# Recommender tower: the first half's grams in a row, its layers between the second half's turns, taller pair strips, weights in one transfer

## The chip, the cores and the metric

The kernel runs on the 8 cores of one Trainium2 chip. Every core takes an eighth of the batch of 2048 samples, 256 samples, and runs the same program; no core talks to another. The metric is the device time in microseconds of the slowest core.

## The reference

Each sample has a dense vector `x` of 128 values and 26 ids, one for each of 26 tables of rows of 128 values. The 26 rows looked up and `x` make 27 features. The reference takes the inner products of all pairs of features (351) and feeds `[x, pairs, x]` through three layers:

```
e = stack([tbl_f[ids[:, f]] for f in range(26)])           # 2048 x 26 x 128
sd = einsum('bfd,bd->bf', e, x)                            # 26 products with x
ss = einsum('bfd,bgd->bfg', e, e)                          # of these the 325 pairs f < g
z = concat([x, sd, ss[f < g]]); h = concat([z, x])         # 607 columns
h = relu(h @ W_top1 + b_top1)                              # 607 x 512
h = relu(h @ W_top2 + b_top2)                              # 512 x 256
y = h @ W_top3                                             # 256 x 1
```

## The kernel before, in words

The 256 samples of a core form two halves of 128, `s = 0` and `s = 1`. The features are brought to `ET`, features in columns, with the 128 dimensions on the partitions. They come in two ways.

Ten small tables (of 1000 rows each) are loaded whole (`small_raw`, lines 239 to 251, on the queue of SP, the sync engine) and looked up on TensorE for both halves at once: VectorE and ScalarE make one-hot matrices of the ids and split each table into a high and a low part (`high_part`, `low_part`), TensorE multiplies (`look_up_part`, line 524) and ScalarE copies the result into `ET` (`looked_up_out`, line 393).

The 16 other tables are gathered: GpSimd issues 32 indirect transfers of 128 rows each (line 286), 16 for each half, with a filler `memset` as a pause after each (line 290). The 16 rows of a half form groups 0 to 4 of 4, 4, 4, 3 and 1 gathers. TensorE turns each group (`turn(s, g)`, line 535: it waits for the group's rows and for a free one of two PSUM slots), and ScalarE copies it into `ET` (`turned_out`, line 400).

When `ET` is full for a half, `grams(s, g)` (line 552) multiplies four samples at a time with themselves, four blocks of eight matmuls for each half; a matmul in fp32 shows as two records. Block n waits for the copies of block n - 2, as there are two PSUM slots. VectorE (line 334) and ScalarE (line 407) copy each block to `gram`, which lies over the tables that are no longer needed: 26 partitions by 26 columns by 256 samples, so that an element of 128 samples of one pair is 512 bytes.

The pairs must lie on partitions for layer 1. A strip of n rows and m columns of `gram` is moved by one transfer into n times m partitions of a chunk of `z` (line 267 on SP's queue, and line 424 on ScalarE's for two strips of the second half). There are four strips, and each is a chunk: `STRIPS` in line 66, of 4, 5, 7 and 10 rows, with 104, 110, 119 and 100 pairs (some doubled, with zero weights).

`layer_1_dense` (line 559) starts the sums of layer 1 with the product of `x` and the sum of two blocks of weights, which VectorE adds (line 354). `layer_1` (line 567) adds the four chunks, each after its own semaphore `z_in`; VectorE makes `h1` (line 337). `layer_2` (line 577) and `layer_3` (line 584) follow, with a relu by ScalarE (line 411) and one by VectorE, and a copy of `y` (line 416).

The order of the work on each engine is written out by hand, at the end of each engine's block. TensorE's is, from line 599: lookups 1 to 7 with turns (0, 0) to (0, 2) among them, lookups 8 and 9 with turn (0, 3) between their parts, turns (0, 4) and (1, 0), grams (0, 0) and (0, 1), turn (1, 1), gram (0, 2), turn (1, 2), gram (0, 3), dense layer 1 of the first half, turn (1, 3), a quarter of the other dense layer 1, turn (1, 4), the rest of it, the four grams of the second half, and then all layers of the first half and all layers of the second. ScalarE's list (lines 427 to 483) and VectorE's (348 to 360) have the matching order. SP issues the weights in seven transfers (lines 252 to 258) behind the small tables, then waits for the copies of each half's grams and issues the strips.

## Time and profile before

| what | us |
|---|---|
| median of 3 runs (lowest, highest) | 86.8 (86.7, 87.1) |
| profiled execution, its own time | 86.91 |
| its span on the slowest core, core 5 | 85.1 |
| spans of the eight cores | 83.2 to 85.1 |
| TensorE busy, of the span | 67.6 (79%) |
| GpSimd busy | 48.4 (57%) |
| ScalarE busy | 39.7 (47%) |
| VectorE busy | 38.7 (45%) |

The span runs from the first to the last instruction of a core; the time of the execution also holds what lies around it. A busy share is an average over stages with different limits: the gathers run until 58 us, and TensorE's last stretch follows. In the rows, PE is TensorE, PEld its weight loads, DVE VectorE, ACT ScalarE, POOL GpSimd, SP the sync engine; a q behind the name is the engine's DMA queue. PEclk is the granted clock of TensorE as a share of 2.4 GHz, so 0.50 is 1.2 GHz.

### The profile page before, as it was taken

The page shows a single profiled execution, that of the slowest core. Times are in us where ns is not written, and L with a number is a line of the kernel's source. Part 1 is how long each engine was busy: PE and PEld are TensorE (multiplying, and loading weights), DVE is VectorE, ACT ScalarE, POOL GpSimd, SP SyncE. Part 2 cuts the span into 40 slices and gives each one's busy share as a digit, 9 for nine tenths or more (in the row PEclk, how much of TensorE's full clock was granted, in tenths as well). Part 3 has the DMA queues.
Part 4 walks back from the last instruction along what each step waited for, and adds up shares of the span by engine and source line. Part 5 has one row for each costly group of instructions (what it writes and reads, how often), then busy time and mean ns, then how long its engine had stood idle before and what let it go on. Part 6 is the DMA issues. An engine that isn't in the chain of part 4 may idle for free.

```text
span 85.1 us, 1265 instructions; the slowest of 8 cores (83.2 to 85.1 us)
## 1 busy us (share of the span) xinstructions
PE 67.6 (79%) x471; PEld 61.5 (72%) x471; DVE 38.7 (45%) x81; ACT 39.7 (47%) x66; POOL 48.4 (57%) x73
## 2 busy tenths in 40 slices
PE   6919999978998697029999460599999999799790
PEld 4707789968997595029989450599899999769760
DVE  1399948999999999200003330003005430510510
ACT  6795439899999972004473460043405430000011
POOL 4578888888888789788787887885000000000000
...
GB/s 12 134 281 207 200 358 166 360 221 221 210 245 65 162 297 252 335 317 90 62 39 31 62 31 39 54 31 62 9 36 66 1 0 23 54 27 0 0 8 0
DMA packets 5599, 10.14 MB, mean 119 GB/s; under 512 B 1397, under 2 KB 2904, under 8 KB 5592
## 3 DMA queue, kind: packets, MB, share of 16 engines
...
q10 hardware_dynamic: 225, 0.11, 0.6%
...
q14 instruction: 3, 0.02, 0.2%
HBM read 9.60 MB, written 0.00 MB: 113 GB/s over the span
## 4 chain that ended last, share of the span: by engine, by line
POOL 49%; PE 30%; issue 9%; DMA 5%; DVE 2%; ACT 2%
POOL rows L286 36%; POOL pause L290 12%; PE ps_gram L552 12%; PE ps_acc L567 9%; DMA rows<-tbl,ids_sb 3%; PE ps_gram L577 3%; PE ps_turn L577 2%; DMA ids_sb<-ids 2%; PE ps_acc L559 2%; DVE h L337 2%; PE ps_turn L535 2%; ACT ET L400 1%; PE ps_gram L584 1%; ACT y L416 0%
## 5 line engine op out<-in xcount | busy, mean ns | idle before, releaser
L286 POOL DMA_INDIRECT rows<-tbl,ids_sb x32 | 35.6, 1111 | 10.0 <-POOL pause L290 8.4
L524 PE MATMUL ps_acc<-one_hot_vector,parts 128*128 128x256 f32 x128 | 19.1, 307 | 1.4 <-DVE parts L327 1.1
L334 DVE COPY small_raw<-ps_gram 26x208 f32<-26x208 f32 x16 | 5.8, 364 | 29.2 <-PE ps_gram L552 29.0
L524 PEld LDWEIGHTS ps_acc<-one_hot_vector,parts 128*128 128x128 f32 x128 | 17.5, 208 | 2.2 <-DVE parts L327 1.5
L552 PE MATMUL ps_gram<-ET 128*122 128x104 f32 x128 | 16.0, 287 | 0.1
L552 PEld LDWEIGHTS ps_gram<-ET 128*122 128x122 f32 x128 | 15.6, 205 | 0.6 <-ACT ET L400 0.3
L322 DVE TENSOR_SCALAR one_hot_vector<-ids_off 128x512 fp32r<-128x512 f16 x32 | 15.7, 559 | 0.0
L400 ACT ACTIVATE ET<-ps_turn 128x512 f32<-128x512 f32 (+2 forms) x10 | 9.0, 916 | 13.4 <-PE ps_turn L535 13.4
L535 PE MATMUL ps_turn<-ident,rows 128*128 128x128 f32 x32 | 6.5, 333 | 10.0 <-DMA rows<-tbl,ids_sb 10.0
L535 PEld LDWEIGHTS ps_turn<-ident,rows 128*128 128x128 f32 x32 | 4.7, 174 | 10.6 <-issue 9.7
L290 POOL MEMSET pause<- 128x256 f32 x32 | 11.9, 372 | 0.0
L327 DVE TENSOR_TENSOR parts<-small_raw,parts 128x1024 fp32r<-128x1024 f32 x9 | 10.8, 1215 | 1.7 <-ACT parts L369 1.6
L369 ACT ACTIVATE parts<-small_raw 128x1024 fp32r<-128x1024 f32 x9 | 9.5, 1070 | 4.1 <-DMA small_raw<-small 4.1
L407 ACT ACTIVATE small_raw<-ps_gram 26x208 f32<-26x208 f32 x16 | 5.4, 337 | 9.9 <-PE ps_gram L552 9.7
L501 PE MATMUL ps_acc<-one_hot_first,small_raw 128*128 128x256 f32 x16 | 6.6, 602 | 1.9 <-DMA small_raw<-small 1.9
L567 PE MATMUL ps_acc<-z,w_pairs 104*128 104x128 f32 (+3 forms) x64 | 7.6, 277 | 0.0
L501 PEld LDWEIGHTS ps_acc<-one_hot_first,small_raw 128*128 128x128 f32 x16 | 5.0, 321 | 3.4 <-DMA small_raw<-small 2.2
L567 PEld LDWEIGHTS ps_acc<-z,w_pairs 104*128 104x128 f32 (+3 forms) x64 | 7.3, 192 | 0.2 <-issue 0.2
L393 ACT ACTIVATE ET<-ps_acc 128x256 f32<-128x256 f32 x10 | 6.4, 638 | 2.3 <-PE ps_acc L524 2.3
L337 DVE TENSOR_SCALAR h<-ps_acc,b_sb 128x128 f32<-128x128 f32 x8 | 2.3, 344 | 7.1 <-PE ps_acc L567 7.1
L411 ACT ACTIVATE h<-ps_gram,b_sb 128x128 f32<-128x128 f32 x1 | 0.4, 367 | 6.8 <-PE ps_gram L577 6.8
L375 ACT ACTIVATE one_hot_scalar<-ids_off,minus_chunk 128x256 fp32r<-128x256 f16 x8 | 3.4, 494 | 0.0
...
## 6 DMA issues: line engine op xcount, KB each, us to landing
...
rows<-tbl,ids_sb POOLq DMA_INDIRECT x32, 4.4
...
```

The costliest lines, as they stand in the source:

```text
L286: pool.indirect_dma_start(out=rows[:, s, n, :], out_offset=None, in_=tables[f], in_offset=bass.IndirectOffsetOnAxis(ap=ids_sb[:, s, n:n + ...
L290: pool.memset(pause[:, :], 0.0).then_inc(paused, 1)
L322: dve.tensor_scalar(one_hot_vector[:, k % PAIR_SLOTS, :, c, :], ids_off[:, t:t + 2, :], float(c), None, ALU.is_equal).then_inc(one_hot_vec ...
L327: dve.tensor_tensor(parts[:, (t - 1) % PART_SLOTS, 1, :], small_raw[:, t, :], parts[:, (t - 1) % PART_SLOTS, 0, :], ALU.subtract).then_inc ...
L369: act.activation(parts[:, (t - 1) % PART_SLOTS, 0, :], small_raw[:, t, :], ACT.Copy).then_inc(part_hi, 1)
L393: act.activation(by_sample(ET[:, :, :, :, 1 + t]), in_samples(ps_acc[:, t % 2, 0:B]), ACT.Copy).then_inc(look_out, 1)
L400: act.activation(ET[:, s, :, :, f:f + k].rearrange("d q r f -> d f r q"), ps_turn[:, n % TURN_SLOTS, 0:k, :].rearrange("d f (r q) -> d f r ...
L501: last = pe.matmul(ps_acc[:, 0, 0:B], small_raw[:, 0, c * D:(c + 1) * D], one_hot_first[:, c, :], start=(c == 0), stop=(c == CHUNKS - 1))
L524: last = pe.matmul(ps_acc[:, t % 2, 0:B], parts[:, (t - 1) % PART_SLOTS, part, c * D:(c + 1) * D], one_hot, start=(c + part == 0), stop=(p ...
L535: last = pe.transpose(ps_turn[:, n % TURN_SLOTS, k, :], rows[:, s, GROUP_STARTS[g] + k, :], ident[:, :])
L552: last = pe.matmul(ps_gram[0:GRAM_ROWS, n % GRAM_SLOTS * PER + q, 0:QUAD * COLS], rows_used, quad[:, :, 1:FEATURES], start=True, stop=True)
L567: last = pe.matmul(layer_1_bank(s, m), w1_pairs[0:k, c, m * P:(m + 1) * P], z[0:k, c, s * P:(s + 1) * P], start=False, stop=(c == PAIR_CHU ...
```

## The change

TensorE's order: turns (0, 3) and (0, 4) follow the last lookup, then come the four grams of the first half in a row, turn (1, 0), both dense layers 1, turn (1, 1), layer 1 of the first half, turn (1, 2), layers 2 and 3 of the first half, turns (1, 3) and (1, 4), the grams of the second half, and its three layers. ScalarE and VectorE get the matching orders; the copy of `y` is made for each half. Layer 2 of the first half uses another PSUM bank, so the second gram block of the second half waits for the first half's `y`. The pairs form five strips in four chunks: 16 rows by 8 columns twice, a chunk of 16 by 2 and 8 by 8, and 10 by 10. All weights and biases are laid out by the host as one array of 128 x 4104 and loaded in one transfer, which SP issues once the first half's gathers have landed.

```diff
...
-STRIPS = [(0, 4, 1, 26), (4, 5, 5, 22), (9, 7, 10, 17), (16, 10, 17, 10)]
-PAIR_CHUNKS = len(STRIPS)
-BY_ACT = (1, 3)
-CHUNK_ROWS = [n * m for _, n, _, m in STRIPS]
+CHUNK_STRIPS = [[(0, 16, 9, 8)], [(0, 16, 17, 8)], [(0, 16, 25, 2), (0, 8, 1, 8)], [(16, 10, 17, 10)]]
+PAIR_CHUNKS = len(CHUNK_STRIPS)
+BY_ACT = (1, 2)
+CHUNK_ROWS = [sum(n * m for _, n, _, m in strips) for strips in CHUNK_STRIPS]
 assert max(CHUNK_ROWS) <= P
-assert all(any(i0 <= i < i0 + n and j0 <= j < j0 + m for i0, n, j0, m in STRIPS)
-           for i in range(FEATURES) for j in range(i + 1, FEATURES))
+
+
+def strip_rows(c):
+
+    at = 0
+    for i0, n, j0, m in CHUNK_STRIPS[c]:
+        yield at, i0, n, j0, m
+        at += n * m
 H1, H2 = 512, 256
 L1_BLOCKS = H1 // P
...
     return full.reshape(P, CHUNKS * D)
-def build(nc, x_t, ids, small, tables, w1, b1, w2, b2, w3, out):
+W_PAIRS_AT = 0
+W_DENSE_AT = PAIR_CHUNKS * H1
+W_AGAIN_AT = W_DENSE_AT + H1
+W2_AT = W_AGAIN_AT + H1
+W3_AT = W2_AT + L1_BLOCKS * H2
+B1_AT = W3_AT + L2_BLOCKS
+B2_AT = B1_AT + L1_BLOCKS
+W_COLS = B2_AT + L2_BLOCKS
+
+
+def lay_out_weights(w1, b1, w2, b2, w3):
+
+    by_part = [lay_out_w1(w1).transpose(1, 0, 2).reshape(P, (PAIR_CHUNKS + 2) * H1),
+               w2.reshape(L1_BLOCKS, P, H2).transpose(1, 0, 2).reshape(P, L1_BLOCKS * H2),
+               w3.reshape(L2_BLOCKS, P).T, b1.reshape(L1_BLOCKS, P).T, b2.reshape(L2_BLOCKS, P).T]
+    return np.concatenate(by_part, axis=1)
+
+
+def build(nc, x_t, ids, small, tables, weights, out):
     with ExitStack() as ctx:
         def sb(name, shape, dt=F32):
             return ctx.enter_context(nc.sbuf_tensor(name, shape, dt))
...
         rows = sb("rows", [P, SUBS, GATHERS, D])
         ET = sb("ET", [P, SUBS, QUADS, QUAD, FPAD])
         z = sb("z", [P, PAIR_CHUNKS, B])
-        w1_pairs = sb("w1_pairs", [P, PAIR_CHUNKS, H1])
-        w1_dense = sb("w1_dense", [P, H1])
-        w1_again = sb("w1_again", [P, H1])
-        w2_sb = sb("w2_sb", [P, L1_BLOCKS, H2])
-        w3_sb = sb("w3_sb", [P, L2_BLOCKS])
-        b1_sb = sb("b1_sb", [P, L1_BLOCKS])
-        b2_sb = sb("b2_sb", [P, L2_BLOCKS])
+        w_all = sb("w_all", [P, W_COLS])
+        w1_pairs = w_all[:, W_PAIRS_AT:W_DENSE_AT].rearrange("p (c n) -> p c n", c=PAIR_CHUNKS)
+        w1_dense = w_all[:, W_DENSE_AT:W_AGAIN_AT]
+        w1_again = w_all[:, W_AGAIN_AT:W2_AT]
+        w2_sb = w_all[:, W2_AT:W3_AT].rearrange("p (c n) -> p c n", c=L1_BLOCKS)
+        w3_sb = w_all[:, W3_AT:B1_AT]
+        b1_sb = w_all[:, B1_AT:B2_AT]
+        b2_sb = w_all[:, B2_AT:W_COLS]
         h1 = sb("h1", [P, L1_BLOCKS, B])
         h2 = sb("h2", [P, L2_BLOCKS, B])
         y = sb("y", [1, B])
...
         z_in = [[sem(f"z_in{s}_{c}") for c in range(PAIR_CHUNKS)] for s in range(SUBS)]
+        Z_LOADS = [len(strips) for strips in CHUNK_STRIPS]
...
             return ps_acc[:, s, m * P:(m + 1) * P]
         def layer_2_bank(s, m):
-            return ps_turn[:, m, 0, :] if s == 0 else ps_gram[:, m * GROUP, :]
+            return ps_gram[:, m * GROUP, :]
         def layer_3_bank(s):
             return ps_gram[0:1, PER + s, :]
...
                 sp.dma_start(small_raw[:, t, :], small[t, :, :]).then_inc(small_in[t], 16)
                 if t == 1:
                     sp.dma_start(x_sb[:, :], x_t).then_inc(x_in, 16)
-            sp.dma_start(w1_dense[:, :], w1[PAIR_CHUNKS, :, :]).then_inc(w_dense_in, 16)
-            sp.dma_start(w1_again[:, :], w1[PAIR_CHUNKS + 1, :, :]).then_inc(w_dense_in, 16)
-            sp.dma_start(w1_pairs[:, :, :], w1[0:PAIR_CHUNKS, :, :].rearrange("c p n -> p c n")).then_inc(w_in, 16)
-            sp.dma_start(w2_sb[:, :, :], w2.rearrange("(c p) n -> p c n", p=P)).then_inc(w_in, 16)
-            sp.dma_start(w3_sb[:, :], w3).then_inc(w_in, 16)
-            sp.dma_start(b1_sb[:, :], b1).then_inc(w_in, 16)
-            sp.dma_start(b2_sb[:, :], b2).then_inc(w_in, 16)
+            sp.wait_ge(rows_in[0][GROUPS - 1], 16 * GROUP_SIZES[GROUPS - 1])
+            sp.dma_start(w_all[:, :], weights).then_inc(w_in, 16)
             for s in range(SUBS):
                 sp.wait_ge(gram_out_act, 2 * GRAMS * (s + 1))
                 sp.wait_ge(gram_out_dve, 2 * GRAMS * (s + 1))
                 b = slice(s * P, (s + 1) * P)
-                for c, (i0, n, j0, m) in enumerate(STRIPS):
+                for c in range(PAIR_CHUNKS):
                     if s == 1 and c in BY_ACT:
                         continue
-                    sp.dma_start(z[0:n * m, c, b], gram[i0:i0 + n, j0 - 1:j0 - 1 + m, b]).then_inc(z_in[s][c], 16)
-
-            sp.wait_ge(y_done, 1)
+                    for at, i0, n, j0, m in strip_rows(c):
+                        sp.dma_start(z[at:at + n * m, c, b], gram[i0:i0 + n, j0 - 1:j0 - 1 + m, b]).then_inc(z_in[s][c], 16)
+
+            sp.wait_ge(y_done, SUBS)
             sp.dma_start(out.rearrange("b o -> o b"), y[:, :]).then_inc(y_out, 16)
             sp.wait_ge(y_out, 16)
...
                 one_hots(k)
                 for t in pair + (BY_SCALAR,) * (pair[1] == BY_SCALAR - 1):
                     low_part(t)
-            dve.wait_ge(w_dense_in, 32)
-            dve.tensor_tensor(w1_dense[:, :], w1_dense[:, :], w1_again[:, :], ALU.add).then_inc(w1_summed, 1)
-            gram_out(0)
-            dve.wait_ge(w_in, 16 * W_LOADS)
-            gram_out(1)
             for s in range(SUBS):
+                gram_out(s)
+                if s == 0:
+                    dve.wait_ge(w_in, 16)
+                    dve.tensor_tensor(w1_dense[:, :], w1_dense[:, :], w1_again[:, :], ALU.add).then_inc(w1_summed, 1)
                 layer_1_out(s)
                 layer_2_out(s)
...
                 act.activation(h2[:, 0, s * P:(s + 1) * P], layer_2_bank(s, 0), ACT.Relu,
                                bias=b2_sb[:, 0:1]).then_inc(h2_out_act, 1)
-            def layer_3_out():
-                act.wait_ge(layer_3_done, SUBS)
-                act.activation(y[:, :].rearrange("o (s b) -> o s b", s=SUBS), ps_gram[0:1, PER:PER + SUBS, :],
-                               ACT.Copy).then_inc(y_done, 1)
+            def layer_3_out(s):
+                act.wait_ge(layer_3_done, s + 1)
+                act.activation(y[:, s * P:(s + 1) * P], layer_3_bank(s), ACT.Copy).then_inc(y_done, 1)
             def strips_out():
                 act.wait_ge(gram_out_act, 2 * GRAMS * SUBS)
                 act.wait_ge(gram_out_dve, 2 * GRAMS * SUBS)
                 for c in BY_ACT:
-                    i0, n, j0, m = STRIPS[c]
-                    act.dma_start(z[0:n * m, c, P:2 * P], gram[i0:i0 + n, j0 - 1:j0 - 1 + m, P:2 * P]).then_inc(z_in[1][c], 16)
+                    for at, i0, n, j0, m in strip_rows(c):
+                        act.dma_start(z[at:at + n * m, c, P:2 * P],
+                                      gram[i0:i0 + n, j0 - 1:j0 - 1 + m, P:2 * P]).then_inc(z_in[1][c], 16)
             act.wait_ge(zero_col_done, 1)
...
             turned_out(0, 2)
             high_part(9)
             looked_up_out(7)
-            turned_out(0, 3)
             looked_up_out(8)
             looked_up_out(9)
+            turned_out(0, 3)
             turned_out(0, 4)
+            for g in range(GRAMS):
+                gram_out(0, g)
             turned_out(1, 0)
-            gram_out(0, 0)
-            gram_out(0, 1)
             turned_out(1, 1)
-            gram_out(0, 2)
             turned_out(1, 2)
-            gram_out(0, 3)
+            act.wait_ge(w_in, 16)
+            layer_2_out(0)
+            layer_3_out(0)
             turned_out(1, 3)
             turned_out(1, 4)
             for g in range(GRAMS):
                 gram_out(1, g)
             strips_out()
-            act.wait_ge(w_in, 16 * W_LOADS)
-            layer_2_out(0)
             layer_2_out(1)
-            layer_3_out()
+            layer_3_out(1)
         @block.tensor
         def _(pe):
...
                     pe.wait_ge(look_out, OH)
                 if g == 0:
                     pe.wait_ge(turn_out, GROUPS * (s + 1))
+                if (s, g) == (1, 1):
+                    pe.wait_ge(y_done, 1)
                 if n >= GRAM_SLOTS:
                     pe.wait_ge(gram_out_dve, 2 * (n + 1 - GRAM_SLOTS))
                     pe.wait_ge(gram_out_act, 2 * (n + 1 - GRAM_SLOTS))
...
             def layer_1(s):
                 for c in range(PAIR_CHUNKS):
-                    pe.wait_ge(z_in[s][c], 16)
+                    pe.wait_ge(z_in[s][c], 16 * Z_LOADS[c])
                     k = CHUNK_ROWS[c]
                     for m in range(L1_BLOCKS):
                         last = pe.matmul(layer_1_bank(s, m), w1_pairs[0:k, c, m * P:(m + 1) * P],
...
             for part in range(2):
                 for t in (OH - 2, OH - 1):
                     look_up_part(t, part)
-                if part == 0:
-                    turn(0, GROUPS - 2)
-            turn(0, GROUPS - 1)
+            turn(0, 3)
+            turn(0, 4)
+            for g in range(GRAMS):
+                grams(0, g)
             turn(1, 0)
-            grams(0, 0)
-            grams(0, 1)
+            pe.wait_ge(w1_summed, 1)
+            for s in range(SUBS):
+                layer_1_dense(s)
             turn(1, 1)
-            grams(0, 2)
+            layer_1(0)
             turn(1, 2)
-            grams(0, 3)
-            pe.wait_ge(w1_summed, 1)
-            layer_1_dense(0)
+            pe.wait_ge(gram_out_act, 2 * GRAMS)
+            pe.wait_ge(gram_out_dve, 2 * GRAMS)
+            layer_2(0)
+            layer_3(0)
             turn(1, 3)
-            layer_1_dense(1, range(0, 1))
             turn(1, 4)
-            layer_1_dense(1, range(1, L1_BLOCKS))
             for g in range(GRAMS):
                 grams(1, g)
-            pe.wait_ge(w_in, 16 * W_LOADS)
-            layer_1(0)
-            pe.wait_ge(turn_out, GROUPS * SUBS)
-            layer_2(0)
+            layer_1(1)
             pe.wait_ge(gram_out_act, 2 * GRAMS * SUBS)
             pe.wait_ge(gram_out_dve, 2 * GRAMS * SUBS)
-            layer_3(0)
-            layer_1(1)
             layer_2(1)
             layer_3(1)
```

## Rows read from the trace of the kernel before

**Rows 1.** Cores of the profiled execution: span and mean granted clock.

```profile
core 1: 84.9 us, clock 0.920
...
core 5: 85.1 us, clock 0.920
...
core 7: 84.9 us, clock 0.920
```

**Rows 2.** Chain that ended last, core 5, by time: start us, us, what.

```profile
51.51 2.58 DMA rows<-tbl,ids_sb
...
61.79 7.07 PE ps_gram L552 x64
...
68.86 3.61 PE ps_acc L567 x32
...
75.88 3.78 PE ps_acc L567 x32
...
83.11 0.37 ACT y L416
```

**Rows 3.** Timeline of core 5, gathers and turns: start us, us, then the instruction.

```profile
31.74 1.96 POOL L286 DMA_INDIRECT rows<-tbl,ids_sb  x1 [0.27 <-POOL pause L290]
...
42.59 0.42 ACT L400 ACTIVATE ET<-ps_turn 128x128 f32<-128x128 f32 x1
...
54.22 1.09 PE L535 MATMUL ps_turn<-ident,rows 128*128 128x128 f32 x4 [3.92 <-DMA rows<-tbl,ids_sb]
...
56.15 0.95 POOL L286 DMA_INDIRECT rows<-tbl,ids_sb  x1 [0.27 <-POOL pause L290]
...
57.70 0.95 POOL L286 DMA_INDIRECT rows<-tbl,ids_sb  x1 [0.27 <-POOL pause L290]
...
60.71 0.27 PE L535 MATMUL ps_turn<-ident,rows 128*128 128x128 f32 x1
```

**Rows 4.** Timeline of core 5, the same matmuls at both clocks.

```profile
48.45 1.85 PE L552 MATMUL ps_gram<-ET 128*122 128x104 f32 x16
...
55.10 3.48 PE L552 MATMUL ps_gram<-ET 128*122 128x104 f32 x16
...
58.37 1.95 PE L559 MATMUL ps_acc<-x_sb,w_dense 128*128 128x128 f32 x8
...
68.70 3.76 PE L567 MATMUL ps_acc<-z,w_pairs 104*128 104x128 f32 x32
```

**Rows 5.** Stretches of core 5, then three of core 2 (columns in the first line).

```profile
core 5: us, PE busy (x) PEld busy (x) DVE busy (x) ACT busy (x) POOL busy (x), PEclk, DMA share, GB/s
33.75:37.80 4.05, 0.00 (x0) 0.00 (x0) 0.87 (x2) 0.00 (x0) 3.24 (x6) 0.81 1.03 331
50.35:53.30 2.95, 0.00 (x0) 0.00 (x0) 0.72 (x2) 0.67 (x2) 2.41 (x5) 1.00 0.14 38
53.45:60.10 6.65, 5.88 (x28) 5.91 (x29) 0.73 (x2) 1.72 (x3) 4.71 (x8) 0.50 0.15 40
61.80:83.40 21.60, 20.02 (x168) 18.32 (x168) 5.87 (x18) 3.73 (x11) 0.00 (x0) 1.00 0.11 21
...
35.25:39.70 4.45, 2.54 (x20) 2.34 (x20) 0.00 (x0) 1.57 (x3) 3.63 (x7) 1.00 0.29 83
45.00:46.60 1.60, 0.00 (x0) 0.00 (x0) 0.54 (x2) 0.49 (x2) 1.33 (x3) 1.00 0.15 41
46.65:50.00 3.35, 3.05 (x15) 3.08 (x16) 0.00 (x0) 1.04 (x1) 2.81 (x6) 0.50 0.15 39
```

**Rows 6.** The second half's strips, core 5: timeline, then two stretches.

```profile
68.90 0.76 DVE L334 COPY small_raw<-ps_gram 26x208 f32<-26x208 f32 x2 [0.95 <-PE ps_gram L552]
...
69.75 2.40 ACTq L424 DMA_DIRECT2D z<-small_raw  x2
...
70.50:71.00 0.50, 0.50 (x7) 0.50 (x6) 0.00 (x0) 0.00 (x0) 0.00 (x0) 1.00 0.00 0
71.00:76.30 5.30, 4.63 (x38) 3.83 (x37) 1.48 (x5) 0.37 (x1) 0.00 (x0) 1.00 0.23 42
```

25 lines of the change are left out of this document (12 added, 13 removed).

## The prediction

> **What bounds the kernel now.** I read the table of cores first: core 5 is the slowest (85.1 us) and cores 1 and 7 are within 0.2 us of it [rows 1], so what any of the late cores loses, the kernel loses. Its profiled execution took 86.91 us, 1.8 us more than its span; the three runs have a median of 86.8 us, so the sum below is made against 86.9 and compared with 86.8.
>
> Then the chain that ended last, in order of time [rows 2]. Up to 51.5 us it is GpSimd issuing gathers one after another; the reader is to see that nothing of TensorE is on it until the rows of the second half arrive. After 61.8 us it is a plain row of TensorE work: 64 gram records (7.07 us), layer 1 of the first half (3.61), its layers 2 and 3, layer 1 of the second half (3.78), and so on to the copy of y, which ends at 83.48. Two facts follow. Before 61.8 the end is set by the gathers, and TensorE has idle time; after it the first half's three layers, from 68.86 to 75.88, are 7.0 us of work that needs nothing from the second half. They stand there as cover: the strips of the second half travel under them.
>
> The timeline of turns and gathers [rows 3] gives the clock of the gathers. Group (1, 2) ends with the gather issued at 51.51 and is turned at 54.22, 2.71 us after issue began, after an idle wait of 3.92 us. The gathers that close groups (1, 3) and (1, 4) are issued at 56.15 and 57.70, so by the same 2.7 us they can be turned at 58.9 and 60.4. The turn of (1, 4) really ran at 60.71, late by 0.3, as TensorE was in dense layer 1.
>
> Last, the granted clock [rows 4, 5]. The same eight gram matmuls (16 records) cost 1.85 us at 2.4 GHz and 3.48 at 1.2; layer 1 costs 3.76 us for 32 records at 2.4 GHz, and 8 records of the same 128-column kind cost 1.95 at 1.2. Half clock doubles TensorE's work. On core 5 TensorE is idle from 33.75 to 37.80, and the clock falls on the way (its mean is 0.81). It is idle again from 50.35, the clock is full to 53.3, and then 0.50 from 53.45 to 60.1, though TensorE is busy for 5.88 of these 6.65 us. Core 2 shows that less is enough: an idle stretch of 1.60 us (45.0 to 46.6) is followed by 3.35 us at 0.50, while from 35.25 to 39.70 the clock stays full though TensorE is idle for 1.9 of the 4.45 us. Today these losses are cheap: what ran slowly up to 60.1 was waiting for gathers anyway, and everything from 61.8 to 83.4 ran at full clock.
>
> **The change, part by part.**
>
> 1. *The first half's grams in a row.* The turn of (0, 3) moves behind the last lookups, and the four gram blocks follow that of (0, 4) instead of standing between turns of the second half. The last gather of that half is issued from 31.74 to 33.70 [rows 3]; its rows are there at about 35.5. Today the turn of (0, 3) stands ahead of 16 lookup records and holds TensorE idle from 33.75 to 37.8 [rows 5]; without it these records end at about 36. The two turns and ScalarE's four copies behind them end near 38, so the grams run from 38 to 45 instead of 43 to 58.6. GpSimd's chain isn't touched: it waits for nothing that moves. The turn of (1, 0) goes behind the grams, where its rows have long landed. Gain at the end by itself: nothing.
>
> 2. *Weights in one transfer, behind the first half's gathers.* 128 x 4104 x 4 bytes = 2.1 MB. While weights moved before, the queues carried 331 GB/s [rows 5], which makes 6.3 us; with gathers among them some 7.5. From an issue near 35.5 it ends at 44 to 45. Who waits: VectorE only after the first half's gram copies (45.8), TensorE through the w1 sum for dense layer 1 (46.5), ScalarE before layer 2 of the first half (56). The bounds are 43 and 47; the cover reaches to about 48. SP issues nothing else meanwhile, as the strips go out at 45.9. Cost: nothing. The w1 sum on VectorE moves by 12 us and may hold one gather issue up by 0.2 us, as it does where it is now.
>
> 3. *Layers of the first half between the turns.* Strips go out at 45.9; those of the second half take 6.6 us from issue to last byte now (69.75 to 76.3 [rows 6]), so all have landed by 52.5. Dense layer 1 of both halves from 46.5, the turn of (1, 1), layer 1 of the first half from 49.3 to 53.3, the turn of (1, 2) at 54.2, layer 2 and 3 to about 57.5. The wait for y in front of the second gram block of the second half is met long before. On ScalarE the copies of h2 and y of the first half now stand ahead of those of (1, 3) and (1, 4), and VectorE's relus of the first half ahead of its gram copies; all wait for a layer that is done before 58.9, when (1, 3) can first be turned. The part takes 7.0 us from the tail and puts it under the gathers. TensorE then is free when (1, 4) lands: turn 60.4 to 60.7, copy 0.42 as for the (0, 4) group [rows 3], grams from about 61.2 instead of 61.79: -0.6 us.
>
> 4. *The tail without its cover.* The grams end at 68.3, and their last copies 0.8 later (now 68.86 and 69.66 [rows 2, 6]): 69.1. Strips are issued at once. First bytes come 1.3 us after the issue: issued at 69.75, no DMA byte before 71.0 [rows 6]. The first strip's 128 packets end 0.6 us later, so layer 1 can start at 71.5, an idle stretch of about 3.2 us. ScalarE now issues three strips, at 1.2 us each by its two now (2.40 us); the third starts at 71.5 and has landed near 73.8. The third chunk waits for it, and two chunks of 0.94 follow: layer 1 ends at 75.7 (now 79.66). The rest is as now, 3.8 us less 0.1 for a copy of half the length: y at 79.4 instead of 83.48. Together with part 3 that is **-4.1 us**: 82.8 us at full clock.
>
> 5. *The strips' shape.* 433 packets become 452, and 4 transfers a half become 5. What the trace shows: four strips of 4, 5, 7 and 10 rows took 5.3 us (71.0 to 76.3) at a mean DMA share of 0.23 [rows 6], that is, few of the 16 engines worked. The bounds are 5.3 us (the rows don't matter) and 0.7 us (216 KB at 331 GB/s). I take half of the upper one, about 2.6 us, since strips of 8 to 16 rows are at least twice as tall for most packets; the issues of part 4 then bind. The Trainium skill ("DMA: Bandwidth & Descriptors", on why a DMA increments its semaphore by 16) says that a transfer from SP or ScalarE runs on the largest number of engines up to 16 that divides the slowest dimension of both sides. By it the fullest engine had 26 + 22 + 17 + 10 = 75 packets and now gets 8 + 8 + 2 + 8 + 10 = 36; the share of 0.23 agrees. The rows per chunk (104 to 119 of 128) don't change a matmul's time.
>
> 6. *The clock.* Here the change gives back. Before the grams TensorE has layer 3 until 57.5 and then only a turn at 58.9 (0.5 us) and one at 60.4 (0.3): of the 3.7 us to 61.2 it is idle for 2.9. In the tail it is idle for 3.2. Both are longer than the 1.60 us that cooled core 2, and both long idle stretches of core 5 ended at half clock. The low stretches seen last 3.3 us (core 2) to nearly 7 (53.4 to 60.1). In the grams a low stretch costs 1.7 us per 8 matmuls: between 1.7 and 2.9 us. In the tail it runs 3 to 6 us past the restart of layer 1, half of which is loss: 1.4 to 2.9 us. On one core it is luck which of them fall, but the kernel is as slow as its unluckiest late core, and three of eight lie within 0.2 us of the slowest. For that core I take 2.3 + 2.3 = **+4.6 us**. A sentence of the Trainium skill speaks against this change as well ("TensorE: Matmul & The Clock Gate", Part 4 on transposes): transposes don't count as busy the same way, so the two turns would not hold the clock; no run here isolates that.
>
> Sum: 86.9 - 0.6 - 3.5 + 4.6 = **87.4 us**, against a median of 86.8.
>
> **Rivals.**
>
> *The clock costs only one low stretch on the late cores* (faster). For it: core 2 held full clock with 1.9 us of idleness in 4.45, and the turns lie inside the gap at 58 to 61. Against it: the tail's 3.2 us is bare. Price 1.2 to 2.9: 84.0 to 85.7 us, middle 84.9. It decides where half clock costs less than 4.1 us in all. Chance 0.30.
>
> *No loss of clock*: 82.8 us. Both idle stretches of more than 2.9 us in rows 5 speak against it. 0.06.
>
> *The first half's layers come late* (weights, strips, or half clock under layer 1, which then takes 7.8 us instead of 3.8). Layer 3 would end near 61, the turn of (1, 3) waits behind it, and the grams start near 63, 1.8 us later than planned; TensorE would be warm then, so the tail alone costs 2.3: 86.9 - 4.1 + 1.8 + 2.3 = 86.9 us. Chance 0.10.
>
> *The strips don't travel faster*, so the change doesn't do what it says there: bytes from 70.4 to 75.6, last chunk from 76, +1.4: 88.8 us with the clock's loss. Against it stands the low DMA share. 0.08.
>
> **How the numbers follow.** My forecast, two low stretches, has 0.46 and spreads from 86.0 to 88.6. A measurement of this kernel tells about 0.5% (0.43 us) from no change. Faster than that: 0.28 of the first rival, 0.06 of the second, 0.03 of the forecast, 0.01 of the third: 0.38. Within it: 0.11 + 0.02 + 0.03 = 0.16. Slower: 0.32 + 0.06 + 0.08 = 0.46. The range from 84.0 to 88.8 leaves out the case without loss, the low edge of the first rival and the top of the last. Cases of both signs hold most of the chance; the forecast's own range is 86.0 to 88.6.
>
> **What would show it.** Right: grams of the second half start near 61.2; a granted clock of 0.5 within 1.5 us of it and again around layer 1 of the second half, on at least one of the late cores; TensorE idle for about 3.2 us before that layer; strips issued near 46, layer 3 of the first half done near 57.5; DMA bytes of the second half's strips over in 3.5 us. Wrong: full clock from 58 us to the end on the slowest core, a wait for weights in front of the sum, a turn of (1, 3) held up by layer 3, or gathers that end later than 60.4.

## The result, and the profile after

| | kernel before | changed kernel |
|---|---|---|
| median (lowest, highest) | 86.9 us (86.7, 87.1) | 88.65 us (88.04, 89.25) |
| profiled execution, its own time | 86.91 | 88.61 |
| spans of the eight cores | 83.2 to 85.1 | 83.8 to 86.8 |

The change makes the kernel slower: ratio of times 1.020, 95% interval 1.011 to 1.029. The forecast was 87.4 us with a range of 84.0 to 88.8; the sign is right and the size 1.2 us short. A second measurement, beside other runs of before (median 86.76), gave 88.08 us, ratio 1.018 (1.014 to 1.021). Some executions fall into a slower state, which the medians include and the ratios leave out, so where the two don't agree the ratio counts.

The table of cores of the changed kernel (before: [rows 1]) shows that the slowest core is also the one with the lowest clock, where core 5 of before had 0.920.

```profile
core 5: 86.4 us, clock 0.921
...
core 7: 86.8 us, clock 0.882
```

The chain that ended last, on core 7 (start us, us, what), answers to [rows 2].

```profile
61.28 9.91 PE ps_gram L577 x64
...
72.05 2.68 DMA z<-small_raw
...
74.77 6.71 PE ps_acc L592 x32
...
84.93 0.27 ACT y L440
```

The 64 gram records of the second half start 0.51 us earlier than before (61.28, was 61.79): the turn of (1, 4) runs at 60.36 instead of 60.71, and its copy takes 0.40 us instead of 1.06, as it no longer holds that of (1, 3). But they last 9.91 us, not 7.07. Then the chain holds a transfer that was not on it before: 2.68 us of strips. Layer 1 of the second half, the same 32 records, takes 6.71 us instead of 3.78. The account closes: -0.51 (start), -7.02 (the first half's layers, 68.86 to 75.88, are gone), +2.84 (grams), +3.58 (from the grams' end at 71.19 to layer 1 at 74.77), +2.93 (layer 1), -0.10 (the rest) is +1.72, and y ends at 85.20 instead of 83.48.

The timeline of core 7 (start us, us, instruction, idle before and its releaser) shows the parts of the change one by one; it answers to [rows 3, 4, 6].

```profile
34.53 0.33 SPq L282 DMA_DIRECT2D w_all<-weights  x1
...
37.33 7.04 PE L577 MATMUL ps_gram<-ET 128*122 128x104 f32 x64 [1.21 <-ACT ET L424]
...
46.23 0.69 DVE L382 TENSOR_TENSOR w_all<-w_all 128x512 f32<-128x512 f32 x1 [1.06 <-DMA w_all<-weights]
...
57.33 0.89 PE L609 MATMUL ps_gram<-h,w_all 128*1 128x128 f32 x4
...
59.31 0.52 PE L558 MATMUL ps_turn<-ident,rows 128*128 128x128 f32 x3 [1.09 <-DMA rows<-tbl,ids_sb]
...
60.36 0.45 PE L558 MATMUL ps_turn<-ident,rows 128*128 128x128 f32 x1 [0.53 <-DMA rows<-tbl,ids_sb]
...
72.06 2.53 ACTq L447 DMA_DIRECT2D z<-small_raw  x3
74.77 6.70 PE L592 MATMUL ps_acc<-z,w_all 128*128 128x128 f32 x32 [3.60 <-DMA z<-small_raw]
```

The reader is to see four things. The first half's grams do run in a row, from 37.33. The weights have landed 11.7 us after their issue, at 46.2, and VectorE waited 1.06 us for them. Layer 3 of the first half is over at 58.2, ahead of the turn of (1, 3), which waits for nothing but its rows. And layer 1 of the second half follows an idle stretch of 3.60 us, which ends with the strips.

The stretches of core 7 (answering to [rows 5]) put the clock beside that; the column after POOL is the granted clock.

```profile
core 7: us, PE busy (x) PEld busy (x) DVE busy (x) ACT busy (x) POOL busy (x), PEclk, DMA share, GB/s
57.00:60.40 3.40, 1.64 (x12) 0.75 (x10) 0.35 (x1) 0.80 (x2) 1.63 (x4) 0.99 0.18 43
60.55:67.00 6.45, 5.97 (x29) 5.72 (x28) 0.73 (x2) 1.20 (x4) 0.00 (x0) 0.50 0.00 0
67.30:73.60 6.30, 3.88 (x37) 3.71 (x35) 2.18 (x6) 2.03 (x6) 0.00 (x0) 1.00 0.03 5
74.10:80.60 6.50, 5.83 (x27) 5.83 (x28) 0.00 (x0) 0.00 (x0) 0.00 (x0) 0.50 0.15 25
81.10:85.20 4.10, 3.12 (x24) 2.25 (x22) 1.48 (x5) 0.64 (x2) 0.00 (x0) 1.00 0.01 4
```

Two stretches of 1.2 GHz: one begins in the gap with the two turns (TensorE idle for 1.8 of the 3.4 us up to 60.4) and lies over the grams, the other begins in the tail's gap and lies over layer 1. In both TensorE is busy nearly all the time, so all of it is paid. From 61.8 to the end, core 5 of before ran at 1.00.

The same two rows on all cores, in us (7.07 and 3.76 at 2.4 GHz):

| core | 0 | 1 | 2 | 3 | 4 | 5 | 6 | 7 |
|---|---|---|---|---|---|---|---|---|
| grams, second half | 8.72 | 7.07 | 8.72 | 7.07 | 9.61 | 9.60 | 10.08 | 9.89 |
| layer 1, second half | 6.68 | 5.47 | 6.32 | 6.37 | 6.55 | 6.55 | 6.79 | 6.70 |
| lost to the clock | 4.6 | 1.7 | 4.2 | 2.6 | 5.3 | 5.3 | 6.0 | 5.8 |

Layer 1 was slow on every core, the grams on six of eight. On cores 1 and 3 layer 3 of the first half came late and the turn of (1, 3) behind it (60.7), so that the idle time before the grams was shorter.

### The profile page after: what moved, and what is told of

The parts are those of the page before. It is cut to its first block, busy times and chain, and to the rows that moved or that the text cites. A ratio compares the mean times of both kernels' runs of the same rounds, so it can differ in the third digit from the quotient of the medians.

```text
span 86.8 us, 1260 instructions; the slowest of 8 cores (83.8 to 86.8 us)
## 1 busy us (share of the span) xinstructions
PE 70.5 (81%) x471; PEld 63.8 (73%) x471; DVE 39.0 (45%) x81; ACT 39.6 (46%) x67; POOL 48.3 (56%) x73
## 4 chain that ended last, share of the span: by engine, by line
POOL 54%; PE 23%; issue 10%; DMA 8%; DVE 2%; ACT 1%; SPq 0%
POOL rows L311 40%; POOL pause L315 14%; PE ps_gram L577 11%; PE ps_acc L592 8%; DMA z<-small_raw 3%; DMA rows<-tbl,ids_sb 3%; PE ps_gram L602 2%; DMA ids_sb<-ids 2%; DVE small_raw L359 1%; DVE h L362 1%; PE ps_turn L558 1%; ACT ET L424 0%; PE ps_gram L609 0%; ACT y L440 0%; SPq L286 0%
## 5 line engine op out<-in xcount | busy, mean ns | idle before, releaser
L547 PE MATMUL ps_acc<-one_hot_vector,parts 128*128 128x256 f32 x128 | 20.0, 309 | 3.1 <-DVE parts L352 1.5
L577 PE MATMUL ps_gram<-ET 128*122 128x104 f32 x128 | 16.9, 302 | 1.7 <-ACT ET L424 1.7
L577 PEld LDWEIGHTS ps_gram<-ET 128*122 128x122 f32 x128 | 16.6, 218 | 2.2 <-issue 1.4
L592 PE MATMUL ps_acc<-z,w_all 128*128 128x128 f32 (+2 forms) x64 | 10.4, 340 | 3.6 <-DMA z<-small_raw 3.6
L592 PEld LDWEIGHTS ps_acc<-z,w_all 128*128 128x128 f32 (+2 forms) x64 | 10.2, 254 | 3.8 <-DMA z<-small_raw 3.8
L362 DVE TENSOR_SCALAR h<-ps_acc,w_all 128x128 f32<-128x128 f32 x8 | 2.3, 343 | 17.4 <-PE ps_acc L592 17.4
L558 PE MATMUL ps_turn<-ident,rows 128*128 128x128 f32 x32 | 5.7, 299 | 4.3 <-DMA rows<-tbl,ids_sb 4.3
L602 PE MATMUL ps_gram<-h,w_all 128*128 128x128 f32 x32 | 4.1, 282 | 0.6 <-DVE h L362 0.5
L524 PE MATMUL ps_acc<-one_hot_first,small_raw 128*128 128x256 f32 x16 | 4.6, 433 | 0.0
L602 PEld LDWEIGHTS ps_gram<-h,w_all 128*128 128x128 f32 x32 | 3.8, 190 | 1.0 <-issue 1.0
## 6 DMA issues: line engine op xcount, KB each, us to landing
w_all<-weights SPq DMA_DIRECT2D x1, 2052.0 KB, 11.7
```

The source lines that it names most:

```text
L547: last = pe.matmul(ps_acc[:, t % 2, 0:B], parts[:, (t - 1) % PART_SLOTS, part, c * D:(c + 1) * D], one_hot, start=(c + part == 0), stop=(p ...
L558: last = pe.transpose(ps_turn[:, n % TURN_SLOTS, k, :], rows[:, s, GROUP_STARTS[g] + k, :], ident[:, :])
L577: last = pe.matmul(ps_gram[0:GRAM_ROWS, n % GRAM_SLOTS * PER + q, 0:QUAD * COLS], rows_used, quad[:, :, 1:FEATURES], start=True, stop=True)
L592: last = pe.matmul(layer_1_bank(s, m), w1_pairs[0:k, c, m * P:(m + 1) * P], z[0:k, c, s * P:(s + 1) * P], start=False, stop=(c == PAIR_CHU ...
L602: last = pe.matmul(layer_2_bank(s, m), w2_sb[:, c, m * P:(m + 1) * P], h1[:, c, s * P:(s + 1) * P], start=(c == 0), stop=(c == L1_BLOCKS - 1))
```

## The experiments

The theory: what the change removes from the tail was cover for two things, the strips' travel and TensorE's clock; the mechanics bring 4 us, the clock takes more than that. Its rivals: the strips or the weights cost the time; or the half clock is an accident of the run and not of the idle gaps.

**The changed kernel with TensorE kept busy in both gaps.** Matmuls on constants that nobody reads fill the gap before the grams and the one before layer 1. Nothing else differs; they write over the first half's sums of layer 1 in PSUM, which VectorE has read by then.

```diff
+def warm(n):
+    for _ in range(n):
+        pe.matmul(ps_acc[:, 0, 0:B], *ones, start=True, stop=True)
...
 layer_3(0)
+warm(9)
 turn(1, 3)
+warm(4)
 turn(1, 4)
+warm(4)
 grams(1)
+warm(30)
 layer_1(1)
```

> The changed kernel with filler matmuls (bf16 ones into a spare PSUM bank, 256 columns) where TensorE waits: 9 after layer 3 of the first half, 4 after each of the turns (1, 3) and (1, 4), 30 between the second half's grams and its layer 1. Theory, the loss is the clock's: grams of the second half take 7.1 us instead of 9.9 and layer 1 of the second half 3.8 instead of 6.7, clock 1.00 from 58 us to the end, and the time falls from 88.6 to about 83 us. Rival, the loss is the uncovered wait for the strips: the fillers change nothing that matters, 87 to 89 us.

Measured: 84.41 us (83.3 to 86.03), ratio 0.970 (0.963 to 0.976) of before. Timeline of core 5, whose mean clock is 1.000:

```profile
61.12 7.07 PE L577 MATMUL ps_gram<-ET 128*122 128x104 f32 x64
...
68.03 3.52 PE L617 MATMUL ps_acc<-const-bfloat16-1.0 128*128 128x256 bf16 x30
...
69.08 3.08 ACTq L447 DMA_DIRECT2D z<-small_raw  x3
...
71.79 3.91 PE L592 MATMUL ps_acc<-z,w_all 128*128 128x128 f32 x32 [0.23 <-DMA z<-small_raw]
...
79.16 0.27 ACT L440 ACTIVATE y<-ps_gram 1x128 f32<-1x128 f32 x1 [1.35 <-PE ps_gram L609]
```

Grams and layer 1 are back at 7.07 and 3.91 us, the start of layer 1 is still 2.7 us after the issue of the strips, and y is done at 79.43. That is the forecast's sum at full clock (79.4) to 0.1 us. One edit that does no useful work takes 4.2 us off the kernel, so the half clock is what makes the change slow, and the idle gaps make the half clock.

The time is still 1.6 us above the 82.8 of that sum, and 1.4 above the 83 expected here. Seven cores span 80.1 to 81.2 us; with the 1.8 us outside the span these would give 82 to 83. Core 7 spans 82.7. Its timeline:

```profile
50.21 3.74 PE L592 MATMUL ps_acc<-z,w_all 128*128 128x128 f32 x32
...
56.86 1.13 DVE L362 TENSOR_SCALAR h<-ps_acc,w_all 128x128 f32<-128x128 f32 x4 [9.22 <-remote]
57.36 2.07 PE L602 MATMUL ps_gram<-h,w_all 128*128 128x128 f32 x16 [2.70 <-issue]
57.65 1.06 ACT L424 ACTIVATE ET<-ps_turn 128x512 f32<-128x512 f32 x1 [5.17 <-remote]
...
60.20 1.18 PE L617 MATMUL ps_acc<-const-bfloat16-1.0 128*128 128x256 bf16 x9
...
61.22 0.49 PE L558 MATMUL ps_turn<-ident,rows 128*128 128x128 f32 x3
...
62.83 7.07 PE L577 MATMUL ps_gram<-ET 128*122 128x104 f32 x64
```

Layer 1 of the first half is done at 53.95, but VectorE's relu begins at 56.86, 2.9 us later, and ScalarE's copy behind the turn of (1, 2), done at 54.66, begins at 57.65. Layers 2 and 3 shift with them, the turn of (1, 3) stands behind layer 3, and the grams start 1.7 us late (62.83 instead of 61.12 on core 5). That is the third rival's place and price (1.8 us), though not with its cause. What held both engines is open: the releaser is given as "remote", which names no instruction. The same delay of VectorE's relu, with the same releaser, stands on core 1 of the changed kernel. And the fillers have a share in the 1.7 us: once layer 3 is late, nine of them (1.18 us) stand between it and a turn whose rows have landed, and two times four stand behind. From the end of layer 3 to the grams it takes 2.6 us here and 1.6 us on core 1 of the changed kernel, which has no fillers.

**Each gap alone.** Only the 30 matmuls before layer 1:

```diff
 grams(1)
+warm(30)
 layer_1(1)
```

> Only the 30 fillers in front of the second half's layer 1. Theory: that layer takes 3.8 us on every core, the grams still meet half clock on some late core (7.1 to 9.9 us), so 85 to 86.5 us, about 2.5 us less than the changed kernel. Rival (wait for the strips alone): 88 to 89.

Only the 17 before the grams:

```diff
 layer_3(0)
+warm(9)
 turn(1, 3)
+warm(4)
 turn(1, 4)
+warm(4)
 grams(1)
```

> Only the fillers between layer 3 of the first half and the second half's grams (9, 4 and 4). Theory: grams take 7.1 us on every core, the tail still loses up to 2.9 us, so 85.5 to 86.5 us. Rival (wait for the strips alone): 88 to 89.

Measured: 86.01 us (85.52 to 93.61), ratio 0.992 (0.989 to 0.996), with the tail filled; 86.5 us (84.7 to 88.36), too scattered for a ratio, with the front filled. The first timeline is of the kernel with the tail filled, core 1, the second of that with the front filled, core 2.

```profile
61.35 9.75 PE L577 MATMUL ps_gram<-ET 128*122 128x104 f32 x64 [0.47 <-ACT ET L424]
...
74.69 3.84 PE L592 MATMUL ps_acc<-z,w_all 128*128 128x128 f32 x32 [0.22 <-DMA z<-small_raw]
```

And:

```profile
61.28 7.07 PE L577 MATMUL ps_gram<-ET 128*122 128x104 f32 x64
...
71.96 6.52 PE L592 MATMUL ps_acc<-z,w_all 128*128 128x128 f32 x32 [3.60 <-DMA z<-small_raw]
```

Each filler mends the stage behind its own gap on all eight cores and leaves the other slow: with the tail filled the grams still take 8.7 to 9.8 us on five of eight cores, with the front filled layer 1 takes 5.5 to 6.8 us on all eight. These are two causes of about the same size. The same gap doesn't always cost: with the tail filled, core 0 idles 2.8 of the 3.6 us in front of the grams and still runs them in 7.07 us. Both medians lie where they were expected, the second on the upper edge. Against 88.65 the tail's fillers are worth 2.6 us, the front's 2.1, both 4.2; against the 88.08 of the second measurement 2.1, 1.6 and 3.7. The front's value is the less certain one, as the executions of that kernel lie up to 3.7 us apart.

**Do turns hold the clock?** The forecast quotes a sentence against it beside its term for the clock, but its sum doesn't rest on that. The fillers are 32-bit turns here, 7, 3, 3 and 22 of them.

```diff
-        pe.matmul(ps_acc[:, 0, 0:B], *ones, start=True, stop=True)
+        pe.transpose(ps_acc[:, 0, 0:P], rows[:, 0, 0, :], ident[:, :])
```

> The gaps of e1 filled with 128x128 fp32 turns (7, 3, 3 and 22 of them) for about the same time, instead of matmuls. If turns hold the clock as matmuls do: about 83 us, clock 1.00 from 58 us on. If they don't count as busy in the same way: half clock around the grams and layer 1 as in the changed kernel, 87 to 89 us.

Measured: 84.86 us (83.63 to 86.88). Stretches of core 4, columns as above:

```profile
57.70:60.60 2.90, 2.39 (x19) 1.91 (x19) 0.03 (x1) 1.18 (x3) 1.07 (x2) 1.00 0.12 34
67.60:71.60 4.00, 2.81 (x26) 2.57 (x25) 0.73 (x2) 0.67 (x2) 0.00 (x0) 1.00 0.24 32
61.00:80.00 19.00, 16.00 (x138) 14.90 (x138) 4.39 (x13) 3.33 (x10) 0.00 (x0) 1.00 0.08 13
```

The clock stays at 1.00 through both gaps and to the end, though in the second gap TensorE has nothing but 22 turns (2.56 us) and then 1.21 us of waiting, and the time is that of the matmul fillers within their scatter (expected were about 83 us). On all eight cores the grams take 7.07 us and layer 1 3.84. The Trainium skill ("TensorE: Matmul & The Clock Gate", Part 4) says of a transpose that it doesn't count as busy the same way; these 32-bit transposes of 128x128 kept the clock as matmuls did, and the measurement decides.

**The old strips in the new order**, with all fillers in.

```diff
-CHUNK_STRIPS = [[(0, 16, 9, 8)], [(0, 16, 17, 8)], [(0, 16, 25, 2), (0, 8, 1, 8)], [(16, 10, 17, 10)]]
+CHUNK_STRIPS = [[(0, 4, 1, 26)], [(4, 5, 5, 22)], [(9, 7, 10, 17)], [(16, 10, 17, 10)]]
-BY_ACT = (1, 2)
+BY_ACT = (1, 3)
```

> e1 (both gaps filled, so that the clock is out of the sum) with the old four strips of 4, 5, 7 and 10 rows. Theory: the second half's strips have no cover now, so their travel counts: bytes for about 5.2 us instead of 2.6, layer 1 of the second half ends 1.4 to 2 us later against its grams, time 85.8 to 86.4 us (e1: 84.4). Rival, the shape doesn't matter: 84.4.

Measured: 89.68 us (88.69 to 90.89), no ratio; far above every expectation. Timeline of core 2, where the clock holds through the tail:

```profile
69.03 1.49 SPq L292 DMA_DIRECT2D z<-small_raw  x2
69.04 3.15 ACTq L447 DMA_DIRECT2D z<-small_raw  x2
73.20 1.16 PE L592 MATMUL ps_acc<-z,w_all 104*128 104x128 f32 x8 [1.68 <-DMA z<-small_raw]
75.10 2.94 PE L592 MATMUL ps_acc<-z,w_all 110*128 110x128 f32 x24 [0.73 <-DMA z<-small_raw]
```

The first chunk is there 4.2 us after the issue instead of 2.7, the second not before 75.1, and layer 1 ends 9.0 us after the issue (78.04) instead of 6.6 (75.70 on core 5 with the new strips). On the four cores that keep their clock in the tail, the taller strips are worth 1.9 to 2.4 us, not the 1.4 that the fourth rival gave them: it counted the bytes' end and not that each single strip is late. Then the fillers no longer reach: TensorE idles 1.68 us, and on cores 0, 4, 5 and 6 the 24 last records take 4.57 to 5.49 us, which is half clock again. Grams were late as well on several cores, up to 2.4 us on core 5. There the trace shows why: layer 1 of the first half waits 1.24 and 0.55 us for the old strips, and its last 24 records then take 4.57 us, at half clock. Layer 3 ends at 61.0, nine fillers follow, and the turn of (1, 3) runs only at 61.92. This is the third rival with its own cause.

**The new strips in the old order.** The kernel before with this part of the change alone.

```diff
-STRIPS = [(0, 4, 1, 26), (4, 5, 5, 22), (9, 7, 10, 17), (16, 10, 17, 10)]
+CHUNK_STRIPS = [[(0, 16, 9, 8)], [(0, 16, 17, 8)], [(0, 16, 25, 2), (0, 8, 1, 8)], [(16, 10, 17, 10)]]
```

> The kernel before with nothing changed but the strips (16, 16, 16 + 8, 10 rows). Theory: their bytes are over in about 3 us instead of 5.3, but layer 1 to 3 of the first half cover them: no change, 86.3 to 86.9 us. Rival, the strips were on the path of the kernel before: up to 1 us faster.

Measured: 87.28 us (86.13 to 88.08), ratio 0.999 (0.991 to 1.006); the median lies above the range expected, the ratio says no change. Stretches of core 4 after the issue of the strips at 68.0, columns as above:

```profile
69.00:70.00 1.00, 1.00 (x11) 1.00 (x10) 0.00 (x0) 0.00 (x0) 0.00 (x0) 1.00 0.45 64
70.00:71.00 1.00, 0.73 (x7) 0.54 (x5) 0.23 (x1) 0.00 (x0) 0.00 (x0) 1.00 0.74 120
71.00:72.00 1.00, 0.73 (x6) 0.76 (x7) 0.90 (x4) 0.00 (x0) 0.00 (x0) 1.00 0.24 47
```

The bytes travel in about 2.5 us at shares up to 0.74, where they took 5.3 us at 0.23 [rows 6]. So the shape does what it says, and it is worth nothing as long as cover stands in front of the strips. By the rule that the prediction takes from the Trainium skill ("DMA: Bandwidth & Descriptors", on why a DMA increments its semaphore by 16), how many engines a transfer runs on, the fullest engine has an estimated 36 packets instead of 75. The trace agrees: 2.5 against 5.3 us is nearly the same ratio.

**The weights earlier.** The changed kernel with all fillers; SP no longer waits for the first half's gathers before the one large transfer.

```diff
-sp.wait_ge(rows_in[0][GROUPS - 1], 16 * GROUP_SIZES[GROUPS - 1])
 sp.dma_start(w_all[:, :], weights).then_inc(w_in, 16)
```

> e1 with the one weights transfer issued right behind the small tables, without the wait for the first half's gathers. Theory: the rows of group (0, 3) land late again, the first half's grams start near 41 us instead of 37.5, its strips and layers shift by the same 3 to 4 us, layer 3 of the first half ends near 61 and holds the turn of (1, 3): 85.5 to 87 us. Rival, the wait is idle talk since the gathers of the second half set the end: 84.4 as e1.

Measured: 86.58 us (85.72 to 86.83), ratio 0.996 (0.989 to 1.002), as expected and 2.2 us over the same kernel with the wait. Timeline of core 0:

```profile
34.56 1.09 PE L557 MATMUL ps_turn<-ident,rows 128*128 128x128 f32 x4 [6.97 <-DMA rows<-tbl,ids_sb]
...
44.51 7.04 PE L576 MATMUL ps_gram<-ET 128*122 128x104 f32 x64 [1.20 <-ACT ET L423]
...
63.65 0.49 PE L557 MATMUL ps_turn<-ident,rows 128*128 128x128 f32 x3
```

The gathered rows of the first half come late behind the weights, TensorE waits 6.97 us for them, its grams run 7 us later than in the changed kernel, and the turn of (1, 3) comes at 63.65 instead of 59.3. The wait in the change is worth its place.

**The weights alone.** The kernel before with the one transfer behind the first half's gathers; the w1 sum moves behind the third gram copy, as it must not stand before the transfer has landed.

```diff
+sp.wait_ge(rows_in[0][GROUPS - 1], 16 * GROUP_SIZES[GROUPS - 1])
+sp.dma_start(w_all[:, :], weights).then_inc(w_in, 16)
...
+gram_out(0, range(0, 3))
+dve.wait_ge(w_in, 16)
...
+gram_out(0, range(3, GRAMS))
```

> The kernel before with nothing changed but the weights: one transfer, issued when the first half's gathers have landed (VectorE adds the two blocks of w1 before its last gram copy of the first half). Theory: rows of group (0, 3) land earlier, TensorE's idle wait of 4 us near 34 goes, the first half's grams start some 4 us earlier, and the end doesn't move, as the second half's gathers set it: 86.3 to 87.0 us. Rival, the weights' place is worth something by itself: more than 0.5 us either way.

Measured: 90.39 us (89.8 to 91.66), ratio 1.040 (1.036 to 1.044). The theory missed: the end does move. The rival, more than 0.5 us either way, held, but gave no size. Timeline of core 6:

```profile
36.92 0.33 SPq L270 DMA_DIRECT2D w_all<-weights  x1
...
47.31 1.08 PE L547 MATMUL ps_turn<-ident,rows 128*128 128x128 f32 x4 [9.97 <-DMA rows<-tbl,ids_sb]
...
58.55 4.91 SPq L279 DMA_DIRECT2D z<-small_raw  x4
58.62 0.95 POOL L298 DMA_INDIRECT rows<-tbl,ids_sb  x1 [0.27 <-POOL pause L302]
...
63.30 0.45 PE L547 MATMUL ps_turn<-ident,rows 128*128 128x128 f32 x1 [2.82 <-DMA rows<-tbl,ids_sb]
```

Two things happen. The rows of the second half that are gathered while 2.1 MB of weights move land late: the turn of (1, 0) waits 9.97 us and runs at 47.31, where it ran at 41.77 on this core before, and in the old order the first half's grams stand behind it, so everything of TensorE slips. Then the first half's strips are issued only at 58.55, just ahead of the last gather, whose rows can be turned 4.7 us after its issue (58.62 to 63.30) instead of 2.7; five of eight cores show it (3.9 to 5.2 us), while on core 2 the last gather (56.91) went out before the strips (58.09) and its turn ran 2.7 us after it. In the changed kernel neither reaches the end: the first half's grams are ahead of the turn of (1, 0), which does wait 2.44 us, and the strips leave at 45.3, twelve microseconds before the last gather. So the weights' place costs 3.6 us in the old order and nothing seen in the new one.

**The cover put back.** Can useful work hold the clock? Layers 2 and 3 of the first half move behind the second half's grams, with fillers in the front gap only: 28 instead of 9 in front of the turn of (1, 3), as layers 2 and 3 are gone from there, then 4 and 4.

```diff
-layer_2(0)
-layer_3(0)
+warm(28)
 turn(1, 3)
+warm(4)
 turn(1, 4)
+warm(4)
 grams(1)
+layer_2(0)
+layer_3(0)
 layer_1(1)
```

> A version meant to be used: layer 1 of the first half stays between the turns, but its layers 2 and 3 go behind the second half's grams, as work that fills the wait for the strips; 28, 4 and 4 fillers in front of the grams, none in the tail. Theory: clock 1.00 from 58 us to the end, layer 1 of the second half starts at the same time as in e1, and nothing of the first half can hold the turn of (1, 3): 83.5 to 84.5 us, with a narrower spread than e1's. Rival: layer 3 of the first half and its waits outlast the strips' travel, 0.5 to 1 us slower than e1.

Measured: 87.19 us (85.8 to 94.07), ratio 0.992 (0.985 to 0.999); expected were 83.5 to 84.5. Timeline of core 7:

```profile
68.31 2.52 ACTq L450 DMA_DIRECT2D z<-small_raw  x3
70.89 0.37 ACT L438 ACTIVATE h<-ps_turn,w_all 128x128 f32<-128x128 f32 x1 [2.72 <-issue]
71.40 0.60 PE L610 MATMUL ps_gram<-h,w_all 128*1 128x128 f32 x4 [2.16 <-ACT h L438]
71.92 3.84 PE L593 MATMUL ps_acc<-z,w_all 128*128 128x128 f32 x32
```

Layer 3 waits for a relu of ScalarE, and that stands behind ScalarE's three strip issues, 2.52 us. The cover got a hole of 2.16 us, on other cores of up to 2.65; behind it six cores took 4.87 to 5.47 us for layer 1. This core kept its clock, and spans 81.1 us. The slowest core of this execution, core 5 with 87.0 us, shows a second weakness:

```profile
57.64 5.50 PE L618 MATMUL ps_acc<-const-bfloat16-1.0 128*128 128x256 bf16 x28 [3.92 <-DVE h L362]
```

VectorE's relu of layer 1 is 3.2 us late there, released as "remote" again. TensorE idles 3.92 us, and the 28 fillers behind that wait run at half clock, 5.50 us instead of 3.3. The turn of (1, 3) stands behind them until 62.98. Here the fillers didn't hold the clock, as the wait stood in front of them. This execution, at 88.77 us, is slower than the median, so the late core stands beside the hole and doesn't explain it.

**The same without the hole.** Both relus of the first half's layer 2 go to VectorE, and 13 short fillers stand beside the layers.

```diff
+dve.wait_ge(layer_2_done, 1)
+biased_relu(h2[:, 0, 0:P], layer_2_bank(0, 0), b2_sb[:, 0:1]).then_inc(h2_out_act, 1)
 layer_2_out(0)
...
 layer_2(0)
+warm(4)
 layer_3(0)
+warm(9)
 layer_1(1)
```

> The version before this one (layers 2 and 3 of the first half behind the second half's grams) lost 2.2 us of cover, as ScalarE's relu of layer 2 stood behind its three strip issues (2.5 us). Here VectorE does both relus of the first half, and 4 and 9 fillers stand around layer 3. Theory: clock 1.00 from 58 us to the end, no idle stretch over 1.5 us in front of the second half's layer 1, 83.5 to 84.5 us. Rival, what kept it slow was not this order: 86 us as before it.

Measured: 85.24 us (84.56 to 89.25), ratio 0.982 (0.977 to 0.987); expected were 83.5 to 84.5. Timeline of core 3:

```profile
74.84 2.05 PE L594 MATMUL ps_acc<-z,w_all 96*128 96x128 f32 x16 [0.64 <-DMA z<-small_raw]
```

The hole is gone and most of the loss with it, but the plain fillers remain 0.8 us better. Layer 1 of the second half starts only 0.1 us later against the strips' issue than with plain fillers. But in the middle of it TensorE now waits 0.64 to 0.68 us for the third chunk, on every core, which it didn't with plain fillers. Why this chunk lands later here is open.

**The change again**, with no edit, for the spread of its time.

> The changed kernel once more, on another chip and with more rounds. If its loss is luck of where half clock falls on each core, its times spread over 2 to 3 us around 88 us while the kernel before stays within 1 us; on the cores at the highest mean clock the span is shorter than on the same core of the kernel before. Rival, a fixed cost: a spread as narrow as the kernel before.

Measured: 88.08 us (87.5 to 88.96), ratio 1.018 (1.014 to 1.021). Its executions lie within 1.5 us, those of before on that chip within 1.6. That is the rival's narrow spread, not the 2 to 3 us of the theory. The fastest of the seven (87.5) is slower than all but one of the twelve of before; what varies by core (spans 83.2 to 85.7 here) hides in the maximum over eight.

**Fillers in the middle as well.** Some cores also fall to half clock near 46 to 50 us, while TensorE waits for the weights' sum; in the kernel with both gaps filled it is core 3 alone. Fifteen more matmuls, ten behind the first half's grams and five behind the turn of (1, 0).

```diff
 grams(0)
+warm(10)
 turn(1, 0)
+warm(5)
 dense_layer_1()
```

> e1 with 10 more fillers behind the first half's grams and 5 behind the turn of (1, 0), where TensorE waits for the weights' sum (2 to 3 us on some cores). Theory: some cores still fall to half clock at 46 to 50 us in e1, which makes the first half's layers late and holds the turn of (1, 3); with the gap filled the slowest core moves towards the others: 83.5 to 84.2 us (e1: 84.4). Rival, that half clock is hidden behind the gathers: 84.4 as e1.

Measured: 85.96 us (83.54 to 88.44), ratio 0.967 (0.961 to 0.974), against 0.970 (0.963 to 0.976) without these fifteen. The clock is 1.00 from 44 to 56 us on all eight cores, and there is no difference that can be told. That fits the rival, that half clock in the middle is paid in time that TensorE has to spare: core 3 with both gaps filled starts its grams at 61.26 and isn't the slowest.

## Why the prediction came out as it did

**Part 1, grams in a row, nothing at the end:** held. They ran from 37.3 to 44.4 (38 to 45 in the working). One sentence of it was wrong: the rows of (1, 0) had not long landed behind the grams. That turn waited 2.44 us for them on core 7, as they were gathered while the weights travelled; nothing at the end hung on it.

**Part 2, weights in one transfer, nothing:** held for this change; they landed at 46.2 on core 7, inside the bounds of 43 and 47 and above the 44 to 45 taken. On core 3 VectorE waited for them until 47.75, outside the bounds; layer 3 then held the turn of (1, 3) until 60.66, but the last gather's rows came later still, so this cost nothing. The reason was incomplete. The working asked who waits for the weights; it did not ask what is queued behind them. The gathers are, and the two experiments that moved this transfer cost 2.2 us (86.58 against 84.41) and 3.6 us (90.39 against 86.76). What protects the change is the wait for the first half's gathers, and that no gram stands behind the turn of (1, 0), which belongs to part 1.

**Part 3, layers between the turns, -7.0 and -0.6 us:** held. Layer 3 was done at 58.2 (57.5), the turns ran at 59.31 and 60.36 (58.9, 60.4), the grams began at 61.28 (61.2).

**Part 4, the tail without cover:** the first chunk was there 2.7 us after the issue, not 2.4, and the idle stretch was 3.60 us, not 3.2. The wait of the third chunk, some 0.4 us in the working, is not seen at half clock, and at full clock is at most 0.2 (with both gaps filled layer 1 took 3.84 to 3.98 us, 3.76 before). The terms offset each other: y came at 79.43 with the clock held, 79.4 in the sum.

**Part 5, strips in half the time:** right in the size of the transfer, 2.5 us. The fourth rival had the right place and too small a price: 1.9 to 2.4 us instead of 1.4 in this tail, and more where the longer wait lowers the clock.

**Part 6, the clock, +4.6 us:** this is the term that was mis-sized. The mechanism, the two places and the order of size were right; on the slowest core the two stretches cost 2.84 and 2.95, together 5.8 us, each at the top of or just over its bounds (1.7 to 2.9, 1.4 to 2.9). The working took the middle of each, and beside it stood that the kernel is as slow as its unluckiest core. Layer 1 was slow on eight of eight cores and took 5.5 to 6.8 us, so the low value of that term was not to be had; the median of the eight losses is 4.9, their maximum 6.0. With 5.8 the sum would have been 88.6, which is the measured 88.61 of the profiled execution; the 0.3 us more of the landing is balanced by the third chunk's wait that didn't show. The sentence of the Trainium skill on transposes that stood beside this part has not been borne out for these turns. It wasn't needed: the two turns of 0.5 and 0.45 us left 1.8 us of idleness in 3.4. (From the end of layer 3 to the grams it is 2.1 us of 3.1, where the working had 2.9 of 3.7; the clock fell all the same.) One reading was off: the idle stretch of core 2 that is given as 1.60 us is a window inside a wait of 2.17 us (from 44.78 to the turn at 46.95), which still is less than the 2.9 and 3.2 us of the working.

**The rivals.** No loss of clock (82.8) was the arithmetic of seven cores of the kernel with fillers; the eighth made it 84.4. One low stretch only was priced at 84.0 to 85.7 us; the kernels with one gap filled, which have just that, took 86.0 and 86.5, as the stretch that is left costs more than was taken. The first half's layers coming late did occur, on single cores, and in the changed kernel it cost nothing, as such a core kept its clock over the grams (cores 1 and 3, which span 83.8 and 85.0 us, under the slowest); once the clock is held everywhere, it is what the kernel is slow by.

**The signs.** All those named for "right" came, within 0.7 us. Three of those named for "wrong" came as well: a wait for weights in front of the sum (1.06 us on core 7), a turn of (1, 3) held up by layer 3 (cores 1 and 3), and a last gather that could be turned only at 61.83 (core 3). The first reached nothing behind it; the other two delayed the grams on cores that then kept their clock over them, so that the slowest core was another.
